# Seven down products of batch 1 as three fp32r products of halves, with three clippings on ScalarE

**Profile.** One profiled execution on the slowest core, in us unless ns is written; L12 is line 12 of the kernel. 1 busy time (PEld: TensorE's weight loads), 2 busy tenths in 40 slices (PEclk: granted clock), 3 DMA queues, 4 the chain that ended last, 5 costly groups with the idle time before them and its releaser, 6 DMA issues.

```text
span 111.0 us, 1506 instructions
## 1 busy us (share of the span) xinstructions
PE 105.3 (95%) x431; PEld 65.6 (59%) x431; DVE 90.4 (81%) x216; ACT 56.4 (51%) x106; POOL 37.9 (34%) x55
## 2 busy tenths in 40 slices
PE   5999999799999999999999999999999999999990
PEld 2553433557575766577666746666666666666640
DVE  0597987967999899268999997888977888788871
ACT  4133675957979272995489524227622442223300
POOL 1162999699099719960460000004000000000000
PEclk9999999999999999999999999999999999999999
DMA  2868990000002877504100039895354320000002
GB/s 67 292 172 283 326 337 24 3 6 0 0 0 76 280 278 281 142 15 120 60 0 0 3 70 256 220 299 155 113 187 139 100 86 0 0 0 0 0 0 94
DMA packets 8551, 12.44 MB, mean 112 GB/s; under 512 B 1072, under 2 KB 3904, under 8 KB 8544
## 3 DMA queue, kind: packets, MB, share of 16 engines
q1 hardware_dynamic: 8256, 12.05, 35.8%
q10 hardware_dynamic: 288, 0.32, 0.8%
HBM read 11.77 MB, written 0.59 MB: 111 GB/s over the span
## 4 chain that ended last, share of the span: by engine, by line
PE 92%; ACT 3%; DVE 1%; issue 1%; DVEq 0%; ACTq 0%
PE bank L1101 24%; PE bank L1061 14%; PE bank L1062 14%; PE bank L1065 13%; PE bank L890 5%; PE bank L944 3%; PE bank L935 2%; PE bank L923 2%; PE bank L1053 2%; PE bank L951 2%; PE bank L914 1%; PE bank L904 1%; PE bank L1041 1%; PE bank L973 1%; ACT pr L744 1%; ACT xh L769 1%
## 5 line engine op out<-in xcount | busy, mean ns | idle before, releaser
L794 ACT ACTIVATE ge<-bank,b_sb 128x512 f32<-128x512 f32 x32 | 21.8, 683 | 30.3 <-PE bank L1065 30.3
L1061 PE MATMUL bank<-xh,w1h 128*128 128x512 f32 x64 | 34.8, 544 | 0.0
L1101 PE MATMUL bank<-sg,w_sb 128*128 128x512 f32 x62 | 31.4, 593 | 0.0
L1062 PE MATMUL bank<-xh,w1l 128*128 128x512 f32 x64 | 25.5, 398 | 0.0
L1065 PE MATMUL bank<-xlo,w1h 128*128 128x512 f32 x64 | 25.3, 395 | 0.0
L626 DVE SCALAR_TENSOR_TENSOR sg<-ge,pg 128x512 f32<-128x512 f32 x31 | 22.0, 711 | 1.2 <-ACT ge L794 1.0
L599 DVE TENSOR_SCALAR bt<-bank,b1p 128x512 f32<-128x512 f32 x24 | 18.0, 748 | 5.5 <-PE bank L1065 5.5
L1061 PEld LDWEIGHTS bank<-xh,w1h 128*128 128x128 f32 x64 | 12.1, 189 | 8.4 <-DVE bt L599 3.4
L1062 PEld LDWEIGHTS bank<-xh,w1l 128*128 128x128 f32 x64 | 12.1, 189 | 6.5 <-issue 5.0
L616 DVE SCALAR_TENSOR_TENSOR pg<-bt,gates 128x512 f32<-128x512 f32 x23 | 15.7, 683 | 0.0
L1101 PEld LDWEIGHTS bank<-sg,w_sb 128*128 128x128 f32 x62 | 11.6, 188 | 4.3 <-issue 1.7
(11 more groups left out here) (111 smaller groups left out, 118.9 us busy)
## 6 DMA issues: line engine op xcount, KB each, us to landing
gates<-gate_rows SPq DMA_DIRECT2D x29, 256.0 KB, 4.2
w_sb<-in_w SPq DMA_DIRECT2D x4, 512.0 KB, 6.7
w_sb<-in_w SPq DMA_DIRECT2D x4, 256.0 KB, 7.0
x_sb<-in_x SPq DMA_DIRECT2D x2, 256.0 KB, 3.5
out<-o_sb SPq DMA_DIRECT2D x1, 256.0 KB, 3.5
out<-o_sb SPq DMA_DIRECT2D x2, 128.0 KB, 1.8
cx<-in_ctx ACTq DMA_DIRECT2D x1, 160.0 KB, 3.4
pk<-in_first ACTq DMA_DIRECT2D x1, 148.5 KB, 4.0
```

What stands on the lines that cost most here:

```text
L794: nc.scalar.activation(ge[n % NS][:], HA[n % 2][:], ACT.Gelu_apprx_sigmoid, bias=b1_sb[:, n % E:n % E + 1]).then_inc(ge_made, 1)
L1061: nc.tensor.matmul(dst[:], high, xh[:, b], start=True, stop=False)
L1062: nc.tensor.matmul(dst[:], low, xh[:, b], start=False, stop=False)
L1101: nc.tensor.matmul(ACC[b][:], w2_sb[:, e], sg[n % NS][:], start=False, stop=last, skip_group_check=True).then_inc(down_done, 1)
```

**Starting point.**

| What | Value |
|---|---|
| time, median of 3 runs | 112.74 us (112.72 to 113.69) |
| profiled execution | 112.83 us, span 111.0 us |
| TensorE (PE) busy | 105.3 us, 95% of the span |
| VectorE (DVE) busy | 90.4 us, 81% |
| ScalarE (ACT) busy | 56.4 us, 51% |
| granted TensorE clock | 1.00 in the mean |
| the chain that ended last | PE 92%, of which the down products (L1101) are 24% and the up products (L1061, L1062, L1065) 41% |
| ScalarE's clipping, two operations (L803, L806) | 678 and 723 ns |

**Reference program.**

```python
xn = xf * rsqrt(mean(xf * xf) + EPS) * norm_scale
logits = xn @ wg + bg
vals, idx = top_k(logits, 4)
gate_full = einsum('tke,tk->te', one_hot(idx, 16), softmax(vals))
h = einsum('th,ehd->etd', xn, w1) + b1[:, None, :]     # 16 experts, 128 -> 256
a = minimum(h[..., ::2], 7.0)
b = clip(h[..., 1::2], -7.0, 7.0)
s = a * sigmoid(1.702 * a) * (b + 1.0)                 # 128 wide
y = einsum('eti,eih->eth', s, w2) + b2[:, None, :]     # 128 -> 128
t = einsum('eth,te->th', y, gate_full)
return x + t
```

**Change tried.** Steps 16, 18, ..., 28 (`THREE`) have the down product as three fp32r matmuls. ScalarE copies the eight even experts' weights to fp32r in two operations after step 4, and VectorE makes their low parts around step 6. In each of the seven steps ScalarE copies `sg` to the high part `sgh`, and VectorE subtracts for the low part `sgl`. The clipping of steps 20, 24 and 28 goes from VectorE (one operation) to ScalarE (two operations), ahead of the activation there. The new tiles lie where `pr`, the attention's exponentials, lay.

```diff
-ON_SCALAR = (0, 2, 3, 4, 6, 7, 10, 11)
+ON_SCALAR = (0, 2, 3, 4, 6, 7, 10, 11, 20, 24, 28)
+THREE = tuple(range(E, STEPS - 3, 2))
...
-        pr = sb("pr", [P, B, G, N])
+        with nc.sbuf_tensor("pr", [P, B, G, N], FP32) as pr:
+            pass
+        w2h = sb("w2h", [I, E // 2, D], FP32R)
+        w2l = sb("w2l", [I, E // 2, D], FP32R)
+        sgh = [sb(f"sgh{s}", [I, N], FP32R) for s in range(2)]
+        sgl = [sb(f"sgl{s}", [I, N], FP32R) for s in range(2)]
...
# VectorE
+            def low_down(h):
+                dve.wait_ge(w2h_made, h + 1)
+                at = slice(h * Q, (h + 1) * Q)
+                nc.vector.tensor_tensor(w2l[:, at], w2_even[:, at], w2h[:, at].bitcast(FP32), ALU.subtract
+                                        ).then_inc(w2l_made, 1)
+            def low_product(n):
+                i = THREE.index(n)
+                dve.wait_ge(sgh_made, i + 1)
+                if i >= 2:
+                    dve.wait_ge(down_done, THREE[i - 2] + 1)
+                nc.vector.tensor_tensor(sgl[i % 2][:], sg[n % NS][:], sgh[i % 2][:].bitcast(FP32),
+                                        ALU.subtract).then_inc(sgl_made, 1)
             def step(n):
                 if n in ON_VECTOR:
                     upper(n)
                 product(n - 1)
                 gated(n)
+                if n - 2 in THREE:
+                    low_product(n - 2)
...
             step(5)
+            low_down(0)
             step(6)
             low_part(2)
+            low_down(1)
             step(7)
...
# ScalarE
+            def high_down(h):
+                act.wait_ge(ov_psum, B)
+                act.wait_ge(den_psum, B)
+                act.wait_ge(w2_in[2 * h], 16)
+                act.wait_ge(w2_in[2 * h + 1], 16)
+                at = slice(h * Q, (h + 1) * Q)
+                nc.scalar.copy(w2h[:, at], w2_even[:, at]).then_inc(w2h_made, 1)
+            def high_product(n):
+                i = THREE.index(n)
+                act.wait_ge(sg_made, n + 1)
+                if i >= 2:
+                    act.wait_ge(down_done, THREE[i - 2] + 1)
+                nc.scalar.copy(sgh[i % 2][:], sg[n % NS][:]).then_inc(sgh_made, 1)
             def step(n):
+                if n in ON_SCALAR and n > E:
+                    upper(n)
                 activate(n)
-                if n in ON_SCALAR:
+                if n in ON_SCALAR and n < E:
                     upper(n)
+                if n - 1 in THREE:
+                    high_product(n - 1)
...
             for n in range(2, 5):
                 step(n)
+            high_down(0)
+            high_down(1)
             renormalise_1(0, 2)
...
# TensorE, in down(n)
+                if n in THREE:
+                    i = THREE.index(n)
+                    pe.wait_ge(w2l_made, e // (2 * Q) + 1)
+                    pe.wait_ge(sgh_made, i + 1)
+                    nc.tensor.matmul(ACC[b][:], w2h[:, e // 2], sgh[i % 2][:], start=False, stop=False,
+                                     skip_group_check=True)
+                    nc.tensor.matmul(ACC[b][:], w2l[:, e // 2], sgh[i % 2][:], start=False, stop=False,
+                                     skip_group_check=True)
+                    pe.wait_ge(sgl_made, i + 1)
+                    nc.tensor.matmul(ACC[b][:], w2h[:, e // 2], sgl[i % 2][:], start=False, stop=False,
+                                     skip_group_check=True).then_inc(down_done, 1)
+                    return
```

More of the change, by code:

```diff
@@ L253, in build @@
         w1h_made = sem("w1h_made"); w1l_made = sem("w1l_made")
+        w2h_made = sem("w2h_made"); w2l_made = sem("w2l_made"); sgh_made = sem("sgh_made"); sgl_made = sem("sgl_made")
         hb_psum = sem("hb_psum"); ha_psum = sem("ha_psum")
@@ L262, in w1_of @@
             return tensor[:, e * W1:(e + 1) * W1]
+        w2_even = w2_sb[:].rearrange("i (k h) d -> i k h d", h=2)[:, :, 0]
         def gates_count(n):
```

**Forecast.** TensorE was taken to bound batch 1. From 112.74 us, 1.1 saved on seven down products and 0.2 added for VectorE's lag at the end gave 111.85 us, range 111.45 to 112.8.

**Outcome.** The kernel now needs 0.61% more time.

The changed kernel took 113.85 us as the median of 20 runs (113.26 to 114.28), against 113.06 us for the kernel before over 20 runs (112.72 to 113.74). The ratio over all runs is estimated at 1.0061 with a 95% interval of 1.0047 to 1.0076 (the two medians alone would give 1.0070). It is slower, by a little; 111.85 us was forecast.

A forecast was written before the change was run, and what follows sets the result against it.

The forecast's parts named there:

- the starting value: Time of the kernel before, from which the forecast subtracted its gain: 112.74 us.
- The gain of TensorE: Batch 1, seven steps: three fp32r products 0.70 us against about 0.86 for fp32, saving about 0.16 each, 1.1 in all.
- The relief: Batch 1, every fourth step: clippings moved off VectorE take back about 0.67 us, part of it returning as idle time.
- The step that failed: Batch 1: VectorE lags 0.3 to 0.6 us without growing further; low part ready shortly before TensorE's third product needs it.
- The way to a slower time: Batch 1: 0.85 us subtractions and clipping waits make TensorE wait every second step; about 113.0 us; over 1% slower: 0.07.
- Batch 0: ScalarE's two weight copies fit into 2.38 us of idle time; VectorE's subtractions there fall mostly into waits.
- A price of the prediction: VectorE's new subtraction in every second step of batch 1: put at 0.65 us; the one alike took 0.85.

**Why the prediction was wrong.**

The main cause of the slower time: in the three steps whose clipping went to ScalarE, VectorE's subtraction stood in its order behind a multiplication that waited for that clipping (1.15, 1.20 and 0.71 us of idle time), and TensorE waited for the subtraction's result. With the subtraction put ahead of that multiplication, and all else as changed, batch 1 from VectorE's clipping of step 16 to its last addition of a full tile took 36.47 us instead of 38.02 (37.70 before the change), and the kernel 0.75% less than before instead of 0.6% more. Of the 2.0 us between the forecast of 111.85 and the 113.85 measured, 0.3 lie in the starting value: 112.74 us over three runs, where 20 runs gave 113.06.

- **The gain of TensorE was right.** Three fp32r products were put at 0.70 us against 0.86 for the fp32 one, 1.1 us over seven steps. They took 0.69. With the clippings back on VectorE this part of batch 1 shortened by 1.25 us and the kernel took 111.95 us against 113.29; that is more than the 0.9 us forecast for the whole change.
- **The relief was thought to be needed, and was not.** Two steps of VectorE were put at 4.55 us against 4.38 for TensorE. They take 4.33 (from 82.68 to 87.01 in the changed kernel), and TensorE's 4.35 (from one third product to the next, 91.17 to 95.52, with the clippings back on VectorE). The subtraction costs 0.60 from start to start, not 0.65, and the rest of a step 1.87, not 1.95, because the record of its last operation overlaps with the next by 0.08 when nothing is waited for. The margin is thin, but VectorE keeps up: with the clippings back, it never waited for ScalarE, and TensorE never for a low part.
- **The step that failed** is that VectorE would lag by 0.3 to 0.6 us without growing further, with the low part ready shortly before TensorE asks for it. The wait for ScalarE's two operations was foreseen and priced at 1.4 us from the moment the odd half is ready. But ScalarE had other work in its own order at that moment: in step 20 the odd half was ready at 79.01 and the clipping began at 79.93, behind an activation and the copy of `sg`; it began 0.57 us late in step 24, behind the copies of `sg` and of the residual, and 0.52 late in step 28, behind the copy of `sg`. Only part of the relief of 0.67 us was to come back as idle time; 1.15, 1.20 and 0.71 us did. And the wait was counted as idle time of VectorE alone, to be set against 0.67 us of relief, when the subtraction that TensorE needs was queued behind it: in step 20 it started 2.05 us after its input was there (80.03 to 82.08).
- The Trainium skill, "PSUM — Partial Sum Buffer", section "Engine vs sequencer instructions", says that the queues of ScalarE and VectorE are strict first in, first out. The trace agrees: the subtraction had its input 1.44 us before VectorE's blocked multiplication began, and did not pass it.
- **The way to a slower time was named in part, and sized too small.** It was said that subtractions of 0.85 us, together with waits for ScalarE's clipping that use up the relief, could make VectorE lag until TensorE waits for low parts in every second step, at 113.0 us. The subtractions took 0.69 and VectorE had the capacity; the waits did it by the order alone. TensorE waited in three of the seven steps, and against the kernel with the clippings back on VectorE it lost 1.29 us from the first of its third products (the ones that read the low part) to the last. A further 0.28 us went at the end, where the last products waited for a late VectorE; about 0.2 had been allowed there.
- **The clipping on ScalarE is not slow in itself.** Moved alone, it left batch 1 at 37.70 us, with VectorE waiting 2.8 us for it unharmed. With the three clippings moved in odd steps instead, where ScalarE is free when the odd half comes and no subtraction follows, batch 1 took 36.45 us, the same as with no clipping moved. In no run did it bring a gain over leaving the clippings on VectorE.
- **Batch 0 was right.** With the halves of the weights alone, the kernel took 113.18 us against 113.29.

What stays open: batch 1 from step 16 on grew by 0.32 us in the profiled executions, while the 20 runs show 0.6% of 113.06, about 0.7 us. About 0.2 of the rest lies outside the span of the trace: the device time is longer than the span by 2.03 us in the mean of the 20 runs of the changed kernel, and by 1.81 and 1.80 us in 23 and 9 runs of the kernel before. With the one order turned round it is 2.02 us, with the clippings back on VectorE 1.82; what this time is was not tested. The profiled execution after was also 0.69 us behind when step 16 began, but five kernels with other parts of the change, or with it reordered, began it between 69.92 and 70.21 us, and only the profiled one of before at 69.46; the first input tile alone came 0.30 us later. That fits scatter ahead of step 16 (the profiled execution of before took 112.83 us, under its median of 113.06), but no run isolates it, and the last 0.2 us were not located.

**What to carry to other kernels.**

When work is moved to a less busy engine, look at what stands ahead of it in that engine's order when its input arrives, and at what stands behind the wait on the engine that was relieved: an operation that another engine needs soon should be issued ahead of a wait, not behind it. Before adding a relief at all, sum the relieved engine's work by starts, not by durations; here it had 4.33 us of work in 4.35 and needed none. Three waits of 2.8 us in all cost nothing here while VectorE had slack; with the slack used up and a subtraction queued behind each of them, three of 3.1 us did.

**What the runs showed of the hardware.**

In these traces a VectorE operation on two tiles of SBUF that began while GpSimd worked on a large tile took up to 1.8 times as long. The timeline of the kernel after, GpSimd's one addition in batch 1 and the product `sg` beside it, and VectorE's first and second subtraction for the weights:

```profile
44.90 1.22 DVE L641 TENSOR_TENSOR w2l<-w_sb,w2h 128x512 fp32r<-128x512 f32 x1
...
50.00 0.68 DVE L641 TENSOR_TENSOR w2l<-w_sb,w2h 128x512 fp32r<-128x512 f32 x1
...
76.90 1.49 POOL L430 TENSOR_TENSOR o_sb<-sum,baseT 128x512 f32<-128x512 f32 x1 [19.01 <-ACT sum L922]
...
77.81 1.13 DVE L635 SCALAR_TENSOR_TENSOR sg<-ge,pg 128x512 f32<-128x512 f32 x1
```

The product took 1.13 us instead of 0.68, and the first subtraction 1.22 instead of 0.68, the latter while GpSimd was making low parts of up weights (4.11 us from 44.44). What began first kept its time: the subtraction at 76.55, under way when GpSimd's addition began, took 0.69, and that addition took 1.49 us instead of the 1.29 in the kernel before, where no such operation was under way. Beside GpSimd's small operations, as one on 128x16 elements (2.93 us from 54.96), `sg` kept its 0.68. The Trainium skill, "SBUF — State Buffer", section "SBUF: two separate sides", says that a VectorE operation with two inputs in SBUF and a GpSimd operation that reads SBUF lock a shared port against each other. The direction agrees; the trace does not show the lock itself.

A price of the prediction may be of this kind, though no run isolates it: the subtraction of 0.85 us that it took as a measure ran at 13.02 us in the attention, while GpSimd wrote other parts of the same tile (11.28 to 14.79 us). Of the seven new ones, six ran with GpSimd idle and one began ahead of it; they took 0.69 in the mean.
